# Three-part f32r products in the single-head attention, full-width leaf products, and a gather and a store moved into the last stage

**Trace summary.** The page is one execution under the profiler, slowest core; times in us unless marked ns, Lnnn a source line. Parts: engine busy times, 40 slices in busy tenths (PEclk is TensorE's granted clock), DMA queues, the critical chain, the costliest instruction groups (busy, mean ns, idle before and its releaser), DMA issues. The chain is left out here.

```text
span 2797.6 us, 38458 instructions
## 1 busy us (share of the span) xinstructions
PE 2209.5 (79%) x11770; PEld 1445.0 (52%) x11814; DVE 1723.6 (62%) x4000; ACT 1078.4 (39%) x1833; POOL 741.3 (26%) x680
## 2 busy tenths in 40 slices
PE   6899939986999842299396699999668887399957
PEld 4233427862333422188255599999642335265635
DVE  5777457776777457532345788988759993332324
ACT  3355410012555320233121477777444663133311
POOL 2210100013100033254000355555325552511220
PEclk9899969997999966599699799999888998555569
DMA  4333116026332000233400455555443331444410
GB/s 160 94 76 70 31 44 287 0 65 224 74 68 64 21 6 4 85 106 107 145 0 31 162 207 187 208 214 202 139 156 77 82 66 42 174 126 161 127 51 30
DMA packets 163975, 291.87 MB, mean 104 GB/s; under 512 B 40449, under 2 KB 130305, under 8 KB 157185
## 3 DMA queue, kind: packets, MB, share of 16 engines
q1 hardware_dynamic: 142288, 160.68, 19.3%
q0 software_dynamic: 21552, 129.58, 13.0%
HBM read 215.21 MB, written 74.19 MB: 103 GB/s over the span
## 5 line engine op out<-in xcount | busy, mean ns | idle before, releaser
L1186 PE MATMUL l2f_e_banks<-l2f_e_xT,l2f_e_w1p 128*128 128x256 f32 x2208 | 270.5, 284 | 1.8 <-DVE l2f_e_w1p L1359 1.8
L1186 PEld LDWEIGHTS l2f_e_banks<-l2f_e_xT,l2f_e_w1p 128*128 128x128 f32 x2208 | 268.3, 193 | 2.2 <-issue 2.2
L925 PE MATMUL l0f_e_po<-l0f_e_w_parts,l0f_e_x_parts 128*128 128x512 f32 x768 | 177.2, 394 | 44.5 <-DVE l0f_e_w_parts L953 44.5
L630 DVE CUSTOM_DVE_ANT_0 l1x_a_junk<-l1x_a_s,l1x_mb 128x512 bf16<-128x512 f32 x256 | 164.8, 688 | 61.9 <-PE l1x_a_s L530 61.9
L630 DVE CUSTOM_DVE_ANT_0 l0x_a_junk<-l0x_a_s,l0x_mb 128x512 bf16<-128x512 f32 x256 | 164.8, 688 | 57.1 <-PE l0x_a_s L530 57.0
L925 PEld LDWEIGHTS l0f_e_po<-l0f_e_w_parts,l0f_e_x_parts 128*128 128x128 f32 x768 | 146.3, 191 | 75.2 <-issue 44.7
L605 ACT ACTIVATE l1x_a_prob<-l1x_a_st 128x1024 f32<-128x1024 f32 x128 | 130.8, 1026 | 115.4 <-PE l1x_a_st L545 114.5
L605 ACT ACTIVATE l0x_a_prob<-l0x_a_st 128x1024 f32<-128x1024 f32 x128 | 130.8, 1026 | 114.0 <-PE l0x_a_st L545 113.1
L634 DVE TENSOR_REDUCE l3x_a_maxes<-l3x_a_s 128x1 f32<-128x512 f32 x256 | 158.2, 681 | 25.0 <-PE l3x_a_s L530 24.7
L1365 DVE TENSOR_TENSOR l2f_e_ht<-l2f_e_hidden,l2f_e_ht 128x256 fp32r<-128x256 f32 x184 | 163.2, 896 | 1.2 <-ACT l2f_e_ht L1247 0.3
L605 ACT ACTIVATE l3x_a_prob<-l3x_a_st 128x1024 f32<-128x1024 f32 x128 | 126.2, 1024 | 94.8 <-PE l3x_a_st L542 94.8
(11 more groups left out here) (551 smaller groups left out, 4691.9 us busy)
## 6 DMA issues: line engine op xcount, KB each, us to landing
leaf_x<-l0f_e_zero SPq DMA_DIRECT2D x12, 1024.0 KB, 27.1
l3f_t_xg<-leaf_x SPq DMA_DIRECT2D x21, 512.0 KB
leaf_y<-l3f_t_y SPq DMA_DIRECT2D x21, 512.0 KB, 3.2
l3f_t_table<-tleaf SPq DMA_DIRECT2D x3, 3080.0 KB
l1f_w<-e1rows SPq DMA_DIRECT2D x8, 1024.0 KB
norm<-back SPq DMA_DIRECT2D x16, 512.0 KB, 7.0
qk_parts<-l0x_p_parts POOLq DMA_DIRECT2D x16, 384.0 KB
l0x_qs<-qk_parts SPq DMA_DIRECT2D x96, 64.0 KB, 3.4
```

What stands on the lines that cost most here:

```text
L630: dve.tensor_tensor_reduce(out=junk[:, T % 2, :], in0=ps_s[:, T % SBANKS, :], in1=mb[:, (g // GROUPS * TPB if per_row else 0) + qt, :], sc ...
L925: mm = pe.matmul(po[:, t % BANKS, :], x_parts[:, xp, c, t * P:(t + 1) * P], w_parts[u][:, wp, c, :], start=n == 0 and c == 0, stop=n == le ...
L1186: mm = pe.matmul(ph[n][:, s % HB, 0:BW], w1p[:, wp, c, n, j, :], xT[u][:, xp, c, b * BW:(b + 1) * BW], start=i == 0 and c == 0, stop=i == ...
```

**Starting point.**

| what | us |
|---|---|
| median of three runs | 2799.46 |
| profiled execution, its own time | 2799.22 |
| its span in the trace | 2797.6 |
| mean granted TensorE clock, of 1 | 0.854 |
| TensorE busy | 2209.5 |
| VectorE busy | 1723.6 |
| ScalarE busy | 1078.4 |
| first and last Exp of layer 2's single-head stage start at | 1412.3, 1472.3 |
| first and last Exp of layer 3's single-head stage start at | 2721.6, 2781.5 |
| the output's store is issued at | 2788.90 |

**Task.**

```python
def _L2_xattn_ref(bert_feature, knowledge_feature, w1_w, w1_b, w2_w, w2_b):
    bf = jnp.einsum('bqd,kd->bqk', bert_feature, w1_w) + w1_b
    scores = jnp.einsum('bqd,bkd->bqk', bf, knowledge_feature) / math.sqrt(d_k)
    attn = jax.nn.softmax(scores, axis=-1)
    output = jnp.einsum('bqk,bkd->bqd', attn, knowledge_feature)
    ...
def _fff(x, node_w, node_b, w1, b1, w2, b2):
    ...                                   # four levels of the tree choose cur
    leaf = cur - N_NODES
    sel = jax.nn.one_hot(leaf, N_LEAVES, dtype=xf.dtype)
    hidden_all = jax.nn.relu(jnp.einsum('nd,ldh->lnh', xf, w1) + b1[:, None, :])
    hidden = hidden_all * sel.T[:, :, None]
    out = jnp.einsum('lnh,lho->no', hidden, w2) + sel @ b2
q, k, v = _fff(x, q_...), _fff(x, k_...), _fff(x, v_...)      # LATENT 256, LEAF_W 64
attn = jax.nn.softmax(jnp.einsum('bqd,bkd->bqk', q, k) * scale, axis=-1)
return jnp.einsum('bqk,bkd->bqd', attn, v)
```

**Modification.** In `single_head_stage` each f32 operand is split into a high and a low f32r part, and each product is made of three (high by high, high by low, low by high) in one PSUM group. ScalarE makes the high parts of q, k, v and of the transposed probabilities, VectorE the low parts of v and of the probabilities, GpSimd the low parts of q and k (VectorE for the first batch). The loop is unrolled and has three score buffers where it had two. In layer 3 the gathers of v are issued inside this stage, two batches ahead, and each batch of the output is stored as it ends. In `trees_stage` the first product takes 128 weight columns instead of 64, the second 128 rows instead of 65 (the rows past 64 are zeros in `ht`), and the Relu moves from ScalarE to VectorE.

```diff
 single_head_stage
-        qb = [st.sb(f"qb{u}", [P, DC, S]) for u in range(2)]
+        qp, kp = ([st.sb(f"{n}p{u}", [P, 2, DC, S], F32R) for u in range(2)] for n in "qk")
+        vp = [st.sb(f"vp{u}", [P, 2, TPB, D], F32R) for u in range(2)]
...
+                    for b in range(B):
+                        sp.wait_ge(o_evac, TPB * (b + 1))
+                        sp.dma_start(store[b].rearrange("(t p) d -> p t d", p=P), out[:, TPB * b:TPB * (b + 1), :]).then_inc(stored, DMA)
...
+                if fetch:
+                    rows(0)
+                    rows(1)
...
+                    for i, (wp, xp) in enumerate(PARTS):          # ((0, 0), (0, 1), (1, 0))
...
+                            mm = pe.matmul(ps_s[:, n % SB, :], qp[b % 2][:, wp, c, t * P:(t + 1) * P], kp[b % 2][:, xp, c, :],
+                                           start=i == 0 and c == 0, stop=i == len(PARTS) - 1 and c == DC - 1)
...
+                            mm = pe.matmul(ps_o[:, n % 2, 0:D], pT[:, n % 2, wp, j, :], vp[b % 2][:, xp, j, :],
+                                           start=i == 0 and j == 0, stop=i == len(PARTS) - 1 and j == TPB - 1)
...
+                    act.copy(pT[:, n % 2, 0], ps_t[:, n % 2]).then_inc(p_high, 1)
+                    if b + 1 < B:
+                        if t < 2:
+                            (high_k, high_q)[t](b + 1)
+                        if t == TPB - 1:
+                            high_v(b + 1)
...
+                    dve.tensor_tensor(pT[:, n % 2, 1], ps_t[:, n % 2], pT[:, n % 2, 0].bitcast(F32), ALU.subtract).then_inc(p_low, 1)
 trees_stage
-        ht = [st.sb(f"ht{u}", [HIDDEN + 1, P]) for u in range(2)]
+        ht = [st.sb(f"ht{u}", [P, P]) for u in range(2)]
...
-                        mm = pe.matmul(ph[0:HIDDEN, n % 2, 0:P], here[n % 4][:, c * HIDDEN:(c + 1) * HIDDEN], xT[n % 3][:, c, :],
+                        mm = pe.matmul(ph[:, n % 2, 0:P], here[n % 4][:, c * HIDDEN:c * HIDDEN + P], xT[n % 3][:, c, :],
...
-                    pe.matmul(po[:, n % 2, 0:D], ht[n % 2][:], here[n % 4][0:HIDDEN + 1, W1_COLS + 1:], start=True, stop=True).then_inc(o_full, 1)
+                    pe.matmul(po[:, n % 2, 0:D], ht[n % 2][:], here[n % 4][:, W1_COLS + 1:], start=True, stop=True).then_inc(o_full, 1)
...
-                    act.activation(ht[n % 2][0:HIDDEN, :], ph[0:HIDDEN, n % 2, 0:P], ACT.Relu,
-                                   bias=here[n % 4][0:HIDDEN, W1_COLS:W1_COLS + 1]).then_inc(h_done, 1)
...
+                    dve.tensor_scalar(ht[n % 2][0:HIDDEN, :], ph[0:HIDDEN, n % 2, 0:P], here[n % 4][0:HIDDEN, W1_COLS:W1_COLS + 1], 0.0,
+                                      ALU.add, ALU.max).then_inc(h_done, 1)
...
-                for b in range(B):
-                    pool.wait_ge(gathered[2][b], TPB * DMA)
```

More of the change, by code:

```diff
@@ L1633, in _, with single_head_stage @@
                 row_stats(dve, k, acc, TILES - 1, evac, TILES, stats_done)
-def single_head_stage(nc, k, name, qT, kT, v, scale, out, gate=None):
+def single_head_stage(nc, k, name, qT, kT, v, scale, out, gate=None, fetch=None, store=None):
+    N = B * TPB
+    SB = 3
     with Stage(nc, name) as st:
-        qb = [st.sb(f"qb{u}", [P, DC, S]) for u in range(2)]
+        qp, kp = ([st.sb(f"{n}p{u}", [P, 2, DC, S], F32R) for u in range(2)] for n in "qk")
+        vp = [st.sb(f"vp{u}", [P, 2, TPB, D], F32R) for u in range(2)]
@@ L1642, in single_head_stage @@
         prob = st.sb("prob", [P, 2, S])
[L1643 to L1648, removed]
+        pT = st.sb("pT", [P, 2, 2, TPB, P], F32R)
+        negm, nbias, psum_row, rinv = (st.sb(n, [P, N]) for n in ("negm", "nbias", "sum", "rinv"))
+        ps_s = st.ps("ps_s", [P, SB, S])
         ps_t = st.ps("ps_t", [P, 2, TPB, P])
@@ L1650, in single_head_stage @@
         ps_o = st.ps("ps_o", [P, 2, 512])
[L1651 to L1654, removed]
-        with nc.Block() as block:
+        (k_high, q_high, v_high, k_low, q_low, v_low, s_full, negm_done, nbias_done, exp_done, t_full, p_high, p_low, o_full, o_evac,
+         r_done, stored) = (st.sem(n) for n in (
+             "k_high", "q_high", "v_high", "k_low", "q_low", "v_low", "s_full", "negm_done", "nbias_done", "exp_done", "t_full",
+             "p_high", "p_low", "o_full", "o_evac", "r_done", "stored"))
@@ new lines, in single_head_stage, with columns_of, _ @@
+        fetched = [st.sem(f"fetched{b}") for b in range(B)]
+        def columns_of(b):
+            return slice(b * S, (b + 1) * S)
+        with nc.Block() as block:
+            if store is not None:
+                @block.sync
+                def _(sp):
+                    for b in range(B):
+                        sp.wait_ge(o_evac, TPB * (b + 1))
+                        sp.dma_start(store[b].rearrange("(t p) d -> p t d", p=P), out[:, TPB * b:TPB * (b + 1), :]).then_inc(stored, DMA)
+                    sp.wait_ge(stored, B * DMA)
@@ L1656, in _, with rows @@
             @block.gpsimd
             def _(pool):
[L1658 to L1663, removed]
+                def rows(b):
+                    for t in range(TPB * b, TPB * (b + 1)):
+                        q = TREES * t + TREES - 1
+                        pool.indirect_dma_start(v[:, t, :], None, fetch[0],
+                                                bass.IndirectOffsetOnAxis(fetch[1][:, q:q + 1], 0)).then_inc(fetched[b], DMA)
@@ new lines, in _ @@
+                if fetch:
+                    rows(0)
+                    rows(1)
+                for b in range(1, B):
+                    pool.wait_ge(k_high, b + 1)
+                    if b >= 2:
+                        pool.wait_ge(s_full, TPB * (b - 1))
+                    pool.tensor_tensor(kp[b % 2][:, 1], kT[:, :, columns_of(b)], kp[b % 2][:, 0].bitcast(F32), ALU.subtract).then_inc(k_low, 1)
+                    pool.wait_ge(q_high, b + 1)
+                    pool.tensor_tensor(qp[b % 2][:, 1], qT[:, :, columns_of(b)], qp[b % 2][:, 0].bitcast(F32), ALU.subtract).then_inc(q_low, 1)
+                    if fetch and b + 1 < B:
+                        rows(b + 1)
@@ L1665, in _ @@
             @block.tensor
             def _(pe):
[L1667 to L1675, removed]
-                        for c in range(DC):
[L1677 to L1703, removed]
@@ new lines, in scores @@
+                def scores(n):
+                    b, t = divmod(n, TPB)
+                    if n >= SB:
+                        pe.wait_ge(exp_done, n - SB + 1)
+                    for i, (wp, xp) in enumerate(PARTS):
+                        if t == 0:
+                            if i == 0:
+                                pe.wait_ge(k_high, b + 1)
+                                pe.wait_ge(q_high, b + 1)
+                            elif xp:
+                                pe.wait_ge(k_low, b + 1)
+                            else:
+                                pe.wait_ge(q_low, b + 1)
+                        for c in range(DC):
+                            mm = pe.matmul(ps_s[:, n % SB, :], qp[b % 2][:, wp, c, t * P:(t + 1) * P], kp[b % 2][:, xp, c, :],
+                                           start=i == 0 and c == 0, stop=i == len(PARTS) - 1 and c == DC - 1)
+                    mm.then_inc(s_full, 1)
@@ new lines, in transposes, with values @@
+                def transposes(n):
+                    pe.wait_ge(exp_done, n + 1)
+                    if n >= 2:
+                        pe.wait_ge(p_low, n - 1)
+                    for j in range(TPB):
+                        mm = pe.transpose(ps_t[:, n % 2, j, :], prob[:, n % 2, j * P:(j + 1) * P], k.ident[:])
+                    mm.then_inc(t_full, 1)
+                def values(n):
+                    b, t = divmod(n, TPB)
+                    if n >= 2:
+                        pe.wait_ge(o_evac, n - 1)
+                    if t == 0:
+                        pe.wait_ge(v_low, b + 1)
+                    for i, (wp, xp) in enumerate(PARTS):
+                        if i == 0:
+                            pe.wait_ge(p_high, n + 1)
+                        elif wp:
+                            pe.wait_ge(p_low, n + 1)
+                        for j in range(TPB):
+                            mm = pe.matmul(ps_o[:, n % 2, 0:D], pT[:, n % 2, wp, j, :], vp[b % 2][:, xp, j, :],
+                                           start=i == 0 and j == 0, stop=i == len(PARTS) - 1 and j == TPB - 1)
+                    mm.then_inc(o_full, 1)
@@ L1705, in _, with high_k @@
+                scores(0)
+                for n in range(N):
+                    if n + 1 < N:
+                        scores(n + 1)
+                    if n:
+                        values(n - 1)
+                    transposes(n)
+                values(N - 1)
             @block.scalar
             def _(act):
[L1707 to L1715, removed]
+                def high_k(b):
+                    if b >= 2:
+                        act.wait_ge(s_full, TPB * (b - 1))
```

(115 more changed lines are left out.)

**Forecast.** TensorE was taken to bound the leaf loop (busy 76.5 of 80 us at clock 0.50) and pace the single-head stages. Savings of 102 + 18 + 19 + 5 = 144 us gave 2655 us, range 2620 to 2700.

**Effect.** Change in run time: -6.1%.

| what | before | after |
|---|---|---|
| median, us | 2800.88 (4 runs) | 2630.9 (4 runs, 2622.43 to 2632.55) |
| ratio, 95% interval | | 0.9387, 0.9364 to 0.9411 |
| profiled execution, its own time, us | 2799.22 | 2622.43 |
| its span, us | 2797.6 | 2620.7 |
| mean granted TensorE clock, of 1 | 0.854 | 0.895 |

A forecast was written before the change was run, and what follows sets the result against it.

The forecast's parts named there:

- The leaf loop speeds up by the clock: Leaf loop: full 128*128 weight tiles raise TensorE's clock from 0.50; 2.6 to 1.4 us a group, 112 us off.
- some exposed weight loads: Leaf loop: weight loads still partly exposed after widening, included in the 1.4 us put for a group.
- Late loads give back 10 us: Leaf loop: DMA share rises from 0.47 to near 0.9, late loads cost 10 us, leaving 102 us net.
- The Relu on VectorE hides: Leaf loop: VectorE does three instructions a group at 0.42 us, 1.25 us against the group's 1.4 us.
- The attentions save 9 us each: Two single-head stages: 3.89 to 3.2 us a tile saves 11 us, longer start takes 2 back; 18 us for both.
- forecast as hidden: Single-head stages: with added copies VectorE and ScalarE each need an estimated 2.5 us a tile, under TensorE's 3.2 us.
- The gathers of v save 19 us: Before the last attention: it starts near 2690 instead of 2714.03, 24 us less about 5 us waiting for v rows.
- the store 5 us: Kernel end: the store, 9 us from issue to end, shrinks to its last quarter, saving 5 us.
- The slower case: Leaf loop and attentions: clock stays 0.50, split copies chain to 4.9 us a tile; 2807 us, slower given 0.03.
- the forecast had 2757: Leaf loop: only the clock stays low, the other savings come; near 2757 us.

The follow-up runs named there:

- first_wide: Kernel after with the second leaf product put back to 65 rows, the first kept at 128 weight columns: 2632.44 us, one run.

**Why the prediction was right, and where a term was too small.**

The main cause of the measured outcome is the width of the first leaf product. Widening its weights from 64 to 128 columns, alone, in the kernel before, took it from 2795.7 to 2676.8 us, 119 us of the 170: TensorE's granted clock in the leaf loop went from 0.50 to 1.00, and the weight loads began to run ahead of the products. With both leaf products narrow again and all else changed, the kernel took 2756.3 us.

- **The leaf loop speeds up by the clock.** Forecast: TensorE bounds the loop at a clock of 0.50, the clock rises when the weight tiles are full, and a group of 128 rows falls from 2.6 to 1.4 us. The direction was right, and so was the change it was laid to: the clock is 1.00 after, and 0.50 again when both products are narrow. In the trace of before, the matmul instructions of the leaf products have weight tiles of 128*64 and 65*128 (174 of 236 in the earlier trace rows), those of the last attention 128*128. The columns cost half, as forecast: a full-width group took 2.19 us at 0.50 and 1.10 at 1.00. With both products narrow again TensorE showed busy for 25.00 of 25.00 us at 0.50, so the busy row alone did not tell which clock would be granted.
- **The size of that term was the error.** The forecast kept "some exposed weight loads" in its 1.4 us. That is nearly what the clock gives with the narrow tile left in: with only the second product widened a group took 1.43 us at the full clock (one run). With 128 columns in the first product the weight loads run ahead as well, 0.33 us less, and a group takes 1.10 us. The trace of before showed what there was to gain: 0.33 us of idle time, at the lower clock, ahead of the first weight load of each of the two products. The loop's 127.4 us are about 93 x (2.62 - 1.43) = 111 for the clock, 93 x 0.33 = 31 for the weight loads, less 15.9 - 4.3 = 12 for late loads; some 2 us more are lost, at least in part in groups at the lower clock after the long waits. The split hangs on the order: a full-width group at the lower clock took 2.19 us, which would give 40 us to the width and 101 to the clock. 1.4 instead of 1.10 us is 28 us over 93 groups, about the whole distance between 2655 forecast and 2631 measured.
- **Late loads give back 10 us.** TensorE was to wait that much more for blocks of rows still on their way. In the trace it waited 12 more: DMA reached a share of 1.00, and one wait of 12.5 us stands behind the reload of a 3 MB leaf table, in a stretch with gathers beside it; neither was run alone.
- **The Relu on VectorE hides.** It does, with little room: in 25 us of the loop VectorE was busy for 21.04 us and TensorE for 22.89. It brings little either: back on ScalarE alone the kernel took 2633.2 us, against 2630.9.
- **The attentions save 9 us each.** The traces show 11.0 and 10.5, by another sum. The products in parts took about what was forecast: the twelve for the values 1.42 us, forecast 1.49, against 1.73 in f32; the six for the scores 1.39 us, forecast about 1.3, against 1.72 in f32. The 1.3 us are not what the 0.124 us for 256 columns give (1.49); six at the rate of layer 0's f32r products of 512 columns, 178 in 40.00 us at a clock of 1.00 in the trace of before (480 to 520 us), would be 1.35. A tile takes 3.47 us on average, not 3.2, mostly because the copies that make the high and low parts of v on ScalarE and VectorE, forecast as hidden, hold up one tile in four; that is 16 x (3.89 - 3.47) = 7 us, not 11. In their place came something that was not forecast: the loop of two bodies used to drain between them. In the timeline of before the transposes of one tile and the next are 8.44 us apart at that seam, where 3.88 was usual, and 3.27 us just ahead of it, where there are no scores to make:

```profile
2745.75 0.60 PE L1685 MATMUL l3f_a_ps_t<-ident_f,l3f_a_prob 128*128 128x128 f32 x4
...
2749.02 0.60 PE L1685 MATMUL l3f_a_ps_t<-ident_f,l3f_a_prob 128*128 128x128 f32 x4
...
2757.46 0.66 PE L1685 MATMUL l3f_a_ps_t<-ident_f,l3f_a_prob 128*128 128x128 f32 x4 [1.56 <-ACT l3f_a_prob L1714]
```

  The seam so cost 8.44 + 3.27 - 2 x 3.88 = 4.0 us, and the unrolled loop has none. That the unrolling and not the parts gave these 4 us is read from the traces; it was not run alone.
- **The gathers of v save 19 us, the store 5 us.** With the gathers issued inside the last attention and the output stored batch by batch, the traces show 21.9 and 5.5. The first values waited 2.0 us for v's low part, where 5 us of waiting were forecast.

The slower case, in which the clock stays at 0.50 and the split copies chain to 4.9 us a tile, did not come. With the clock at 0.50, both leaf products narrow again, the kernel still took 2756.3 us, for which the forecast had 2757. That closeness is in part luck: the attentions, gathers and store together saved 43.3 us there by the medians (38 to 49), where 42 were forecast and the traces of before and after show 48.9.

**What to carry to other kernels.**

Read the granted clock beside TensorE's busy time: here a stretch that was busy throughout at 0.50 had a factor of two in it (2.19 against 1.10 us for a full-width group), and filling the weight tile with columns whose results nobody reads cost no streamed column (128 moving columns before and after; at 0.50, from 2420 to 2500 us of before, a matmul instruction with 128 moving columns took 435 ns on average over a 128*64 tile and 421 over a 128*128 one) and was followed by the full clock. Look at what ended the idle time of the weight loads too: "issue" before each of them, beside a narrow tile, was worth another 0.33 us of 1.43. Once TensorE was twice as fast, the next limit was one that the profile of before had shown: a DMA share of 0.47 became 1.00 for 25 us, and waits for blocks of rows grew from 4.3 to 15.9 us.

**What the runs showed of the hardware that was not expected.**

- Either of the two leaf products widened was followed by a clock of 1.00; neither, by 0.50, with TensorE busy for 25.00 of 25.00 us. In the kernel after each of the two alone was run once; in the kernel before, the first alone gave 1.00 as well.
- Weight tiles of 128 rows by 64 columns between tiles of 128 by 128 left 0.17 us of idle time before their own loads and as much before the next product's, while 65 rows by 128 columns left none (0.0 us over 174 loads in the trace of first_wide; 2632.44 us against 2651.14). The loads start 0.10 us or more ahead of their products beside tiles of 128 columns in the trace of after, and with the products beside tiles of 64 in that of before.
- After a wait of 12.5 us the clock was back at the lower level, 0.50 from 2475.91 to 2478.10: the next groups took 2.19, 2.13 and 1.74 us, then 1.10 again.
